# Causal attention: the value product kept per 128-query sub-block in ring banks, its closing product as one block-diagonal matmul

**Profile.** How to read it: one execution, slowest core, us unless ns; L and a number is a source line. 1 busy time by engine, 2 the same in 40 slices (tenths; PEclk the granted TensorE clock), 3 DMA queues, 4 the chain that set the end, 5 groups by cost and what they waited for, 6 DMA issues and landing times. The chain is left out here.

```text
span 4868.0 us, 100989 instructions
## 1 busy us (share of the span) xinstructions
PE 4346.1 (89%) x39002; PEld 2617.2 (54%) x39002; DVE 3127.4 (64%) x6052; ACT 2852.8 (59%) x5802; POOL 1430.0 (29%) x2222
## 2 busy tenths in 40 slices
PE   4888888886985999999999999779999999999985
PEld 2666666664332555555555555545555555555544
DVE  4777777777886556666666665446666666666653
ACT  2777777774883555555565565325556555555541
POOL 4323322330001233334333331123333333334220
PEclk9999999998986899999999999779999999999987
DMA  1200000000000000000000000000000000000003
GB/s 24 32 2 2 2 3 2 3 2 4 1 1 0 2 2 2 2 2 2 2 2 2 2 2 2 5 1 2 2 2 2 2 2 2 2 2 2 2 6 54
DMA packets 348175, 22.49 MB, mean 5 GB/s; under 512 B 346388, under 2 KB 347700, under 8 KB 347700
## 3 DMA queue, kind: packets, MB, share of 16 engines
q1 hardware_dynamic: 347700, 16.03, 4.5%
HBM read 7.88 MB, written 6.42 MB: 3 GB/s over the span
## 5 line engine op out<-in xcount | busy, mean ns | idle before, releaser
L551 DVE TENSOR_REDUCE L3a_mx<-L3a_r 128x1 f32<-128x512 f32 (+4 forms) x1344 | 771.1, 628 | 330.0 <-PE L3a_r L415 322.5
L551 DVE TENSOR_REDUCE L2a_mx<-L2a_r 128x1 f32<-128x512 f32 (+4 forms) x1344 | 771.0, 628 | 330.0 <-PE L2a_r L415 322.5
L415 PE MATMUL L2a_r<-L2a_vT,L2a_qT 32*128 32x512 f32 (+3 forms) x3488 | 880.6, 526 | 13.0 <-DVE L2a_mx L551 12.3
L415 PE MATMUL L3a_r<-L3a_vT,L3a_qT 32*128 32x512 f32 (+3 forms) x3488 | 880.6, 526 | 13.0 <-DVE L3a_mx L551 12.3
L514 ACT ACTIVATE L3a_e<-L3a_r 128x512 f32<-128x512 f32 (+3 forms) x1344 | 669.0, 570 | 268.0 <-PE L3a_r L394 264.4
L514 ACT ACTIVATE L2a_e<-L2a_r 128x512 f32<-128x512 f32 (+3 forms) x1344 | 669.1, 570 | 265.5 <-PE L2a_r L394 261.9
L394 PE MATMUL L3a_r<-L3a_qT,L3a_vT 32*128 32x512 f32 (+4 forms) x3488 | 770.1, 510 | 5.0 <-DMA L3a_qT<-L3a_nm 4.8
L394 PE MATMUL L2a_r<-L2a_qT,L2a_vT 32*128 32x512 f32 (+4 forms) x3488 | 769.8, 511 | 3.7 <-DMA L2a_qT<-L2a_nm 3.6
L1434 POOL TENSOR_SCALAR win_xw<-win_xr,win_mv,win_rs 32x343 f32<-32x343 f32 (+7 forms) x432 | 327.9, 779 | 702.8 <-ACT win_rs L1222 702.7
L415 PEld LDWEIGHTS L3a_r<-L3a_vT,L3a_qT 32*128 32x128 f32 x3488 | 384.8, 189 | 156.7 <-DVE L3a_mx L551 89.9
L415 PEld LDWEIGHTS L2a_r<-L2a_vT,L2a_qT 32*128 32x128 f32 x3488 | 384.7, 189 | 156.6 <-DVE L2a_mx L551 89.9
(11 more groups left out here) (362 smaller groups left out, 6990.4 us busy)
## 6 DMA issues: line engine op xcount, KB each, us to landing
L2a_qT<-L2a_nm SPq DMA_DIRECT2D x768, 0.5 KB, 2.0
L3a_qT<-L3a_nm SPq DMA_DIRECT2D x768, 0.5 KB, 2.0
T<-in_x SPq DMA_DIRECT2D x16, 384.0 KB, 3.8
out<-T SPq DMA_DIRECT2D x16, 384.0 KB, 4.0
win_mq<-win_nmt SPq DMA_DIRECT2D x256, 3.1 KB, 1.7
win_msk<-in_L_conv_pos_emb SPq DMA_DIRECT2D x49, 0.2 KB
L2a_qT<-L2a_nm SPq DMA_DIRECT2D x32, 0.2 KB, 1.8
L3a_qT<-L3a_nm SPq DMA_DIRECT2D x32, 0.2 KB, 1.8
```

Of the source, the lines that this page charges most:

```text
L415: return nc.tensor.matmul(bank_of(x)[:, o:o + c1 - c0], QT_[g0:g0 + C, img % 2, q0:q0 + P], VT[g0:g0 + C, img % 2, c0:c1], start=start, st ...
L551: return nc.vector.tensor_reduce(to, frm, AX.X, ALU.max)
```

**Starting point.**

| | us |
|---|---|
| median of 3 runs (lowest to highest) | 4871.97 (4871.01 to 4875.54) |
| profiled execution, span | 4868.0 |
| PE busy | 4346.1 (89%), 39,002 matmul instructions |
| PE weight loads busy | 2617.2 (54%), 39,002 |
| VectorE busy | 3127.4 (64%) |
| ScalarE busy | 2852.8 (59%) |
| GpSimd busy | 1430.0 (29%) |
| L487 pv matmuls, L3a and L2a layer, busy union | 356.8 and 354.3, 3,680 instructions each |

**Task.**

```python
t = t + _L2_attn_ref(_ln_t(t), L2_attn_W_Q, L2_attn_W_K, L2_attn_W_V)
t = t + _L2_ffn_ref(...)
t = t + _L3_attn_ref(_ln_t(t), L3_attn_Wq, L3_attn_Wk, L3_attn_Wv)
t = t + _L3_ffn_ref(...)

def _L2_attn_ref(embeddings, W_Q, W_K, W_V):   # _L3_attn_ref: the same, weights transposed
    Q, K, V = embeddings @ W_Q, embeddings @ W_K, embeddings @ W_V
    scores = jnp.einsum('bqd,bkd->bqk', Q, K) * scale
    masked = jnp.where(causal, scores, -inf)
    return jnp.einsum('bqk,bkd->bqd', jax.nn.softmax(masked, axis=-1), V)
```

**Patch.** The value product of every full block now takes the form that block 0 had: key tile u is loaded into the column group of each 128-query sub-block i, and 128 queries stream past each, so a key tile with 512 queries takes four matmuls of 128 columns in place of one of 512, and the accumulator is 128x128. The tail block keeps its form. The accumulator bank ACC is gone; every pv batch takes a bank of the ring, which grows to eight. ScalarE copies the first batch's 128x128 sums of a block to SBUF, and VectorE adds those of the later batches to it. The final of a full block is one matmul: 128x128 weights by a 128x132 block-diagonal matrix WFB. The setup products use ring banks.

```diff
-    RING, RE = 7, 21
+    RING, RE = 8, 21
...
-            timed += [(b - 1 + LAG, ("acc", img, j)), (later[0] if later else b + LAG + 3, ("final", img, j))]
+            timed += [(at, ("acc", i, jj, x, y)) for at, i, jj, x, y in BATCHES if (i, jj) == (img, j)]
+            timed += [(later[0] if later else b + LAG + 3, ("final", img, j))]
...
-    BANKED = [x for x in WORK if x[0] in ("mask", "score", "vT", "q", "final") or x[0] == "max" and x[1] not in MASK_AT]
+    BANKED = [x for x in WORK if x[0] in ("mask", "score", "vT", "q", "pv", "final") or x[0] == "max" and x[1] not in MASK_AT]
...
+    COPY = {x[1:]: n for n, x in enumerate(y for y in WORK if y[0] == "acc" and y[3] == score_at(*y[1:3]))}
+    ADD = {x[1:]: n for n, x in enumerate(y for y in WORK if y[0] == "acc" and y[1:] not in COPY)}
+    assert [x[:2] for x in COPY] == [x[1:] for x in FINAL]
...
-        O = sb("o", [P, 2, QB])
-        O0 = sb("o0", [P, QB])
+        O = sb("o", [P, 2, P])
         RD = sb("rd", [P, 2, QT])
         OT = sb("ot", [P, 2, QT, C])
         A = sb("A", [C, QT, C])
-        WF = sb("wf", [P, C + 1])
+        WF, WFB = sb("wf", [P, C + 1]), sb("wfb", [P, QT, C + 1])
...
-        ACC = pb("acc", [P, QB])
 
         def bank_of(x):
+            if x[0] == "acc":
+                x = ("pv", *x[1:])
             return R[PLACE[("mask", x[1]) if x[0] == "max" and x[1] in MASK_AT else x] % RING]
 
...
+                dve.wait_ge(w_zero, 1)
+                for g in range(QT):
+                    r = slice(g * C, (g + 1) * C)
+                    nc.vector.tensor_copy(WF[r, C:C + 1], k.ident[0:C, 0:1]).then_inc(w_out, 1)
+                    nc.vector.tensor_copy(WFB[r, g, 0:C], R[3][r, 0:C]).then_inc(w_out, 1)
+                    nc.vector.tensor_copy(WFB[r, g, C:C + 1], k.ident[0:C, 0:1]).then_inc(w_out, 1)
+                dve.wait_ge(w_out, 4 + 3 * QT)
 
...
+                    elif old[0] == "pv" and old[1:] in COPY:
+                        pe.wait_ge(acc_copied, COPY[old[1:]] + 1)
+                    elif old[0] == "pv":
+                        pe.wait_ge(acc_added, ADD[old[1:]] + 1)
...
-                        pe.wait_ge(acc_read, FINAL[x] + 1)
-                        for i in range(q_tiles(j)):
-                            r = rows(QT * j + i)
-                            o = i * (C + 1)
-                            out = O[:, FINAL[x] % 2] if j else O0
-                            last = nc.tensor.matmul(bank_of(x)[0:r, o:o + C + 1], out[:, i * P:i * P + r], WF[:],
-                                                    start=True, stop=True)
-                        last.then_inc(item_full, 1)
+                        pe.wait_ge(acc_copied, FINAL[x] + 1)
+                        added = [n for y, n in ADD.items() if y[:2] == (img, j)]
+                        if added:
+                            pe.wait_ge(acc_added, added[-1] + 1)
+                        if j < TAIL:
+
+                            nc.tensor.matmul(bank_of(x)[:, 0:QT * (C + 1)], O[:, FINAL[x] % 2],
+                                             WFB[:].rearrange("p q c -> p (q c)"),
+                                             start=True, stop=True).then_inc(item_full, 1)
+                        else:
+                            nc.tensor.matmul(bank_of(x)[0:LAST, 0:C + 1], O[:, FINAL[x] % 2, 0:LAST], WF[:],
+                                             start=True, stop=True).then_inc(item_full, 1)
                     elif kind == "pv":
                         _, img, j, n0, n1 = x
-                        first = score_at(img, j)
+                        bank = bank_of(x)
+                        bank_free(x)
                         pe.wait_ge(exp_done, n1)
                         masked = [n for n in range(n0, n1) if n in MASK]
                         if masked:
                             pe.wait_ge(mask_done, MASK[masked[-1]] + 1)
-                        if n0 == first:
+                        if n0 == score_at(img, j):
                             pe.wait_ge(v_ready, img + 1)
-                            pe.wait_ge(acc_read, FINAL[("final", img, j)])
-                        order = [u for bank in score_banks(j) for u, *_ in bank]
+                        order = [(u, c0) for n in range(n0, n1) for u, c0, *_ in SCORES[n][2]]
                         for n in range(n0, n1):
                             for u, c0, c1, o in SCORES[n][2]:
                                 r = rows(u)
 
-                                same = [y for y in order if y % 4 == u % 4]
-                                cuts = [(C * (u % 4), c0, c1, u == same[0], u == same[-1])]
-                                if j == 0:
-                                    cuts = [(C * i, i * P, (i + 1) * P, u == 0, u == i) for i in range(u, QT)]
-                                for cg, a, b, start, stop in cuts:
-                                    last = nc.tensor.matmul(ACC[cg:cg + C, a:b], V[0:r, img % 2, u, :],
-                                                            E[0:r, n % RE, o + a - c0:o + b - c0],
-                                                            start=start, stop=stop)
+                                if j < TAIL:
+                                    cuts = [(i, i * P - c0, (i + 1) * P - c0, [y for y, c in order if c <= i * P])
+                                            for i in range(c0 // P, QT)]
+                                else:
+                                    cuts = [(u % 4, 0, LAST, [y for y, c in order if y % 4 == u % 4])]
+                                for i, a, b, same in cuts:
+                                    last = nc.tensor.matmul(bank[C * i:C * i + C, 0:b - a], V[0:r, img % 2, u, :],
+                                                            E[0:r, n % RE, o + a:o + b],
+                                                            start=u == same[0], stop=u == same[-1])
...
-                        _, img, j = x
-                        final = ("final", img, j)
-                        w = width(j)
-                        act.wait_ge(pv_done, score_at(img, j + 1))
-                        if FINAL[final] >= 2:
-                            before = next(y for y in FINAL if FINAL[y] == FINAL[final] - 2)
+                        _, img, j, n0, n1 = x
+                        if x[1:] not in COPY:
+                            continue
+                        n = COPY[x[1:]]
+                        w = min(width(j), P)
+                        act.wait_ge(pv_done, n1)
+                        if n >= 2:
+                            before = next(y for y in FINAL if FINAL[y] == n - 2)
                             act.wait_ge(item_full, FILLED[before] + 1)
-                        if j:
-                            last = nc.scalar.copy(O[:, FINAL[final] % 2, 0:w], ACC[:, 0:w])
-                        else:
-
-                            for i in range(QT):
-                                g, c = slice(i * C, i * C + C), slice(i * P, i * P + P)
-                                last = nc.scalar.copy(O0[g, c], ACC[g, c])
-                        last.then_inc(acc_read, 1)
+                        nc.scalar.copy(O[:, n % 2, 0:w], bank_of(x)[:, 0:w]).then_inc(acc_copied, 1)
...
+                    elif x[0] == "acc" and x[1:] in ADD:
+                        _, img, j, n0, n1 = x
+                        n = FINAL[("final", img, j)]
+                        w = min(width(j), P)
+                        dve.wait_ge(acc_copied, n + 1)
+                        if ADD[x[1:]]:
+                            dve.wait_ge(acc_added, ADD[x[1:]])
+                        dve.wait_ge(pv_done, n1)
+                        o = O[:, n % 2, 0:w]
+                        nc.vector.tensor_tensor(o, o, bank_of(x)[:, 0:w], ALU.add).then_inc(acc_added, 1)
```

More of the change, by code:

```diff
@@ L219, in causal_attention @@
         R = [pb(f"r{i}", [P, QB]) for i in range(RING)]
-        ACC = pb("acc", [P, QB])
         def bank_of(x):
+            if x[0] == "acc":
+                x = ("pv", *x[1:])
             return R[PLACE[("mask", x[1]) if x[0] == "max" and x[1] in MASK_AT else x] % RING]
-        w_in, w_mm, w_out = sem("w_in"), sem("w_mm"), sem("w_out")
+        w_in, w_mm, w_zero, w_out = sem("w_in"), sem("w_mm"), sem("w_zero"), sem("w_out")
         with nc.Block() as block:
@@ L236, in _ @@
                 b = k.basis[:, 0:C]
-                nc.tensor.matmul(ACC[0:C, 0:C], WQ[:], b, start=True, stop=True).then_inc(w_mm, 1)
-                pe.wait_ge(w_out, 1)
-                nc.tensor.matmul(ACC[0:C, 0:C], WK[:], b, start=True, stop=True).then_inc(w_mm, 1)
+                nc.tensor.matmul(R[0][0:C, 0:C], WQ[:], b, start=True, stop=True).then_inc(w_mm, 1)
+                nc.tensor.matmul(R[1][0:C, 0:C], WK[:], b, start=True, stop=True).then_inc(w_mm, 1)
                 pe.wait_ge(w_out, 2)
-                nc.tensor.matmul(ACC[0:C, 0:C], WQB[:], WKB[:], start=True, stop=True).then_inc(w_mm, 1)
-                pe.wait_ge(w_out, 3)
```

(15 more changed lines are left out.)

**Forecast.** The prediction took TensorE to bound both attentions and counted its time in the value and closing products: 4872 + 70 - 125 - 5 = about 4812 us, range 4765 to 4885 us.

**After the run.**

| | before | after |
|---|---|---|
| median, us (lowest to highest) | 4873.76 (4871.01 to 4879.46) | 4712.93 (4709.36 to 4717.89) |
| profiled span, us | 4868.0 | 4708.6 |
| PE busy, us; matmul instructions | 4346.1; 39,002 | 4141.0; 51,290 |
| mean granted clock of TensorE | 0.949 | 0.942 |

Both attention layers give it: from VectorE's first to its last closing multiplication L2a takes 1363.6 us where it took 1439.5, L3a 1359.2 where it took 1444.4, together 161 us.

What follows compares the result with a forecast made beforehand.

Steps and rivals of the forecast that it cites:

- value product: Pv in full blocks: four 128-column matmuls at 0.125 us each cost 0.11 us more per four key tiles, +70 us.
- closing product: Final of blocks 1 to 5: PE held about 0.26 us instead of 0.91, saving 0.65 us per block, -125 us.
- an eighth bank: PSUM ring: an eighth bank shared with pv gives a little slack in the score stretches, -5 us.
- the rest: Smaller ScalarE copies and three VectorE adds per image: both engines have idle time during pv, so nothing counted.
- PE is 99% busy: Middle of L2a: matmuls busy 395.72 of 400 us, so TensorE was taken to bound both attentions.
- The forecast's way to a slower kernel: Pv batches: PE can't feed up to 96 short instructions at 31 ns; about 4997 us, or 4905; slower given 0.19.

**Why the prediction was wrong.**

The forecast was 60 us faster: value product +70 us, closing product -125, an eighth bank -5, the rest nothing. It came out 161 us faster. The direction was right, but two terms were mis-sized far beyond the others: the eighth bank (92 us where 5 were forecast) and the value product (its step made the kernel 10 to 15 us slower where 70 were forecast, and PE less busy, not more).

- **Main cause, mis-sized: the eighth PSUM bank.** The forecast gave it 5 us, reasoning that the accumulator takes one of the eight anyway. By the kernel's order of work the accumulator, which takes a bank anew for each batch and gives it back when copied or added, takes only 10 of the 200 turns of the ring per image, so the scores and maxima nearly always have eight. Both ways of using the eight banks were run: with a ring of seven and the accumulator in the eighth bank (value product and final as in the change) the kernel took 4801.8 us, with a shared ring of eight 4712.9. With the whole change and a ring of seven the kernel took 4804.6 us, with eight 4712.9: 92 us, the largest part of the 161 in this order of steps, with the closing product's 87 close behind, and the term furthest from its forecast. A ring of six took 5065.5 us. In the trace of the change PE's weight loads for scores, maxima and q wait 284 us in L2a, with the ring of seven 328 us (51.0 + 189.3 + 43.5 against 158.1 + 154.8 + 14.9); 44 us twice is 88. That this is near the 92 us supports the account and does not prove it, as part of such idle time has other causes. The step that failed was to take "PE is 99% busy" as "PE is at its rate", and so to give the bank almost nothing. In the score stretches of a ring of seven fewer matmuls ran side by side, as the next one waited for a bank that had not been read: the weight loads of the maxima waited 91.1 us for VectorE in L2a with seven banks and 24.3 with eight, and the same matmuls of the maxima covered 890.5 and 817.6 us.
- **The value product, mis-sized: PE does not get busier with it.** In one column group the short instructions follow each other in a chain; the forecast took 0.125 us for each, a link, and so 1.0 us for four key tiles. A batch of ten tiles has 20 links in 2.39 us, 0.12 each even with the time that the last one takes to end (the drain), against a quarter of 0.45 us for 512 columns: the extra weight loads hardly show. And the forecast missed that batches of ten tiles, two per image, filled groups unevenly before (2.76 us, as long as twelve tiles) and take 2.39 us now. PE's busy time for the value product fell by 17.5 us (711.1 to 693.6 us over both layers) where 70 us more were forecast. The forecast's way to a slower kernel, that PE could not feed up to 96 short instructions at 31 ns each, did not happen: 96 took 2.83 us, 29 ns each.
- **The closing product, near in PE time, part of it given back.** 125 us were forecast; PE's busy time for it fell by 113 us (218.4 to 105.1). Going from four matmuls to the single one, on a ring of seven with the accumulator in its own bank, made the kernel 87 us faster (4889.2 to 4801.8). An estimate from the two profiled executions has the rest: 18 us more waiting for the maxima over both layers and 15 us more lost to the clock (0.946 to 0.942).
- **Missed: the wait for the maxima.** The negated maxima of a block reach the queries by eight small DMAs, issued one after another by one queue. For block 5, whose maxima end only five score banks ahead of its first score, VectorE has them at 2513.6 us in the trace of the change, the last transfer is issued at 2519.1, and PE can start at 2521.3. Part of what PE saves in the value product and the final just ahead of that it spends waiting: 8.6 us over both layers before, 56.7 after. Some of these waits also bring a stretch at half clock (8 of 16 in L2a). The 128-column form alone, with its own accumulator bank and four-matmul finals, was 10 us slower than the kernel before by its ratio (4889.2 us), although its value product is shorter; longer waits for the maxima (30.4 us against 8.6 over both layers) and the lower clock (0.946 against 0.949) make up the difference by estimate. With the maxima scheduled two banks earlier the changed kernel took 4623.6 us, 89 us less; its mean granted clock was 0.952 against 0.942. The missing part of the clock times the span gives the time lost to the clock as 222 us against 273, so 51 us, and PE's waits before the scores fell from 56.7 to 16.2 us, 40 us. But PE's waits for VectorE before the matmuls of q went too, 23 us over both layers. The three make 114 us where 89 were measured, so how much each of them counts stays open.
- **Right: ScalarE and VectorE.** In the kernel before, with three quarters of ScalarE's copies of the sums left out, the time stayed as it was (ratio 1.0003), and the VectorE adds with the accumulators in the ring cost 3 us, which is within the noise.

So the sum that the medians show is +15 (form, with the waits it brings; 10 by the ratio), -87 (final, net of waits), +3 (placement and adds), -92 (eighth bank). The steps were run in this order only. Whether the shared eighth bank gains the same with the old form of the value product, and whether earlier maxima help the kernel before, was not tried.

**What to carry to other kernels.**

Where several engines drain a ring of PSUM banks, a nearly full busy time of PE says little about its rate: add up the idle time of its weight loads by releaser, look at how much time the same matmuls cover, and price a bank by running with one less (here each further bank was worth less than the one before it). Before counting saved TensorE time as gain, look for the transfers that the next stage waits for, with the time that it takes to issue them, and move their producer earlier by as much as was saved; an exposed wait can be paid twice, the second time in clock. When work is dealt to column groups by tile index, count the fullest group of each batch, not the tiles.

**What the hardware showed that was not expected.**

- 128x32 weights with 128 columns, in four column groups: 96 matmul instructions, each with its own weight load, in 2.83 us, 29 ns each; with 64 columns 50 in 1.03 us until the next work, 21 ns each.
- Idle spells of 1.44 us (the 128-column form alone, before a score block) and of 2.24 us (the whole change) were each followed by a stretch at a granted clock of 0.50. So were six waits of only 0.82 us in L2a of the whole change, while eight waits of 1.1 to 2.3 us there were not.
- Eight small transfers of the maxima, issued from 2513.7 to 2519.1 us by one queue, landed 2.0 us (median) after each issue: the issuing takes longer than the landing.
